# Self-attention of a decoder layer on 64x64 blocks instead of 128x128 blocks

**Profiler page.** How to read it: one execution, slowest core, us unless ns; L and a number is a source line. 1 busy time by engine, 2 the same in 40 slices (tenths; PEclk the granted TensorE clock), 3 DMA queues, 4 the chain that set the end, 5 groups by cost and what they waited for, 6 DMA issues and landing times.

```text
span 367.4 us, 7432 instructions
## 1 busy us (share of the span) xinstructions
PE 338.9 (92%) x2510; PEld 291.9 (79%) x2510; DVE 270.7 (74%) x520; ACT 248.7 (68%) x603; POOL 216.9 (59%) x184
## 2 busy tenths in 40 slices
PE   0988999999999999999999999999868989979896
PEld 0676989999999999999999999999854445467786
DVE  5999967767758676676866767677679999886844
ACT  1566688878787788788778787877642567646540
POOL 8756875775575567566557647657623588862100
PEclk9999999999999999999999999999999999999899
DMA  7780120102012012000200200013500000000002
GB/s 225 173 202 1 29 80 7 29 17 71 0 29 86 0 29 85 1 0 29 86 0 29 86 0 29 3 19 40 58 0 2 0 2 3 3 0 2 0 30 86
DMA packets 22051, 14.38 MB, mean 39 GB/s; under 512 B 10633, under 2 KB 21905, under 8 KB 22033
## 3 DMA queue, kind: packets, MB, share of 16 engines
q1 hardware_dynamic: 22032, 14.14, 15.1%
HBM read 12.04 MB, written 1.05 MB: 36 GB/s over the span
## 4 chain that ended last, share of the span: by engine, by line
PE 67%; DVE 18%; ACT 5%; issue 4%; POOL 4%; DMA 1%; SPq 0%; ACTq 0%; POOLq 0%; DVEq 0%
PE bank L784 20%; PE bank L829 10%; PE bank L845 10%; PE bank L795 7%; PE bank L815 7%; PE bank L804 3%; PE bank L967 3%; PE bank L1001 2%; DVE xn L1100 2%; DVE sin_t L1157 2%; DVE fhm_lo L1366 2%; POOL xprobs L553 1%; ACT expd L632 1%; DVE xsc L1309 1%; DMA xr<-in_x 1%
## 5 line engine op out<-in xcount | busy, mean ns | idle before, releaser
L474 POOL TENSOR_TENSOR qk<-cos_t,sin_t 128x512 f32<-128x512 f32 x64 | 82.5, 1289 | 84.2 <-DVE sin_t L1157 84.2
L632 ACT ACTIVATE expd<-masked,nmax 128x128 f32<-128x128 f32 x128 | 49.9, 391 | 33.9 <-DVE nmax L1168 33.9
L1155 DVE TENSOR_TENSOR cos_t<-bank,cst 128x512 f32<-128x512 f32 x64 | 43.9, 685 | 32.6 <-ACT swapped L624 32.6
L623 ACT ACTIVATE swapped<-bank 64x512 f32<-64x512 f32 x64 | 38.1, 595 | 15.6 <-PE bank L784 14.6
L1157 DVE TENSOR_TENSOR sin_t<-swapped,cst 128x512 f32<-128x512 f32 x64 | 47.8, 747 | 0.0
L784 PE MATMUL bank<-xT_hi,wqk_hi 128*128 128x512 f32 x128 | 43.6, 422 | 1.7 <-DVE cos_t L1155 1.0
L784 PE MATMUL bank<-xT_lo,wqk_hi 128*128 128x512 f32 x128 | 40.5, 398 | 0.0
L784 PE MATMUL bank<-xT_hi,wqk_lo 128*128 128x512 f32 x128 | 40.3, 397 | 0.0
L624 ACT ACTIVATE swapped<-bank 64x512 f32<-64x512 f32 x64 | 37.8, 590 | 0.8
L1188 DVE TENSOR_TENSOR ao_lo<-bank,ao_hi 128x512 fp32r<-128x512 f32 x32 | 22.0, 688 | 20.2 <-ACT ao_hi L653 20.1
L815 PE MATMUL bank<-probsT,vals 128*128 128x128 f32 x256 | 34.1, 276 | 2.9 <-DVE ao_lo L1188 1.4
(11 more groups left out here) (150 smaller groups left out, 798.8 us busy)
## 6 DMA issues: line engine op xcount, KB each, us to landing
w_st<-in_L_attn_w_qkv SPq DMA_DIRECT2D x24, 256.0 KB, 3.5
wo_st<-in_L_attn_w_out SPq DMA_DIRECT2D x8, 256.0 KB, 2.7
xr<-in_x SPq DMA_DIRECT2D x4, 256.0 KB, 3.7
kblk<-kT SPq DMA_DIRECT2D x16, 64.0 KB, 3.2
out<-xn SPq DMA_DIRECT2D x8, 128.0 KB, 1.7
cx<-in_ctx SPq DMA_DIRECT2D x3, 256.0 KB, 6.7
xn<-in_L_ffn_A SPq DMA_DIRECT2D x1, 512.0 KB, 3.9
xn<-in_L_ffn_B SPq DMA_DIRECT2D x2, 256.0 KB, 5.0
```

The source lines that it names most:

```text
L474: pool.tensor_tensor(qk[h][i][:, :], cos_t[i][:, :], sin_t[i][:, :], ALU.add).then_inc(qk_roped[i], 1)
L623: act.activation(swapped[i][0:S, :], bk[S:P, :], ACT.Copy)
L632: i = act.activation(expd[h][:, t, :], masked[h][:, t, :], ACT.Exp, bias=nmax[h][:, t:t + 1], scale=1.0, accum_out=rsum[h][:, t:t + 1])
L1155: dve.tensor_tensor(cos_t[i][:, :].rearrange("p (b n) -> p b n", n=S), bk[:, :].rearrange("p (b n) -> p b n", n=S), cos.unsqueeze(1).to_br ...
```

**Starting point.**

- time, median of 3 runs: 371.29 us (369.32 to 374.6)
- the profiled execution: time: 369.3 us
- the profiled execution: span: 367.4 us
- busy: PE / PEld: 338.9 us (92%) / 291.9 us (79%)
- busy: DVE / ACT / POOL: 270.7 us (74%) / 248.7 us (68%) / 216.9 us (59%)
- chain that ended last, by engine: PE 67%, DVE 18%, ACT 5%, issue 4%, POOL 4%
- the same chain, lines of the change: L795 (scores) 7%, L815 (values) 7%, L804 (transposes) 3%
- granted TensorE clock, mean: 0.995

**Reference program.**

```python
def _L0_attn_ref(x, w_qkv, w_out):          # x (16, 64, 256), w_qkv (256, 6144), w_out (2048, 256)
    HEADS = 16
    HEAD_DIM = 128
    ...
    q = q * cos + _rotate_half(q) * sin
    k = k * cos + _rotate_half(k) * sin
    scores = jnp.einsum('bhid,bhjd->bhij', q, k) * scale
    causal = jnp.tril(jnp.ones((S, S), dtype=bool))
    scores = jnp.where(causal, scores, -jnp.inf)
    attn = jax.nn.softmax(scores, axis=-1)
    out = jnp.einsum('bhij,bhjd->bhid', attn, v)
    out = jnp.transpose(out, (0, 2, 1, 3)).reshape(B, S, -1)
    return out @ w_out
```

**Change tried.** Scores are formed per sequence: eight matmuls of 64x64 in place of four of 128x128. They are written side by side, alternating between output partitions 0 to 63 and 64 to 127, so that a unit's scores fill 128x256 instead of 128x512. Mask, maximum, exponential and normalisation work on 128x256, with the 64-column causal mask that the cross-attention already has. A transpose takes two neighbouring 64-column tiles at once, so there are two per unit instead of four, and the copy out of PSUM is half as long. The product with the values is eight matmuls per unit with 64 rows of values as weights and 64 columns of the transposed probabilities, alternating between rows 0 to 63 and 64 to 127; the two kinds write to two PSUM banks (6 and 7), and the copies out of them put the columns back in order. Bank 7 is also used by the preparing transposes, so waits between the two uses are added in the first and the last turn.

```diff
-        BQ, BK, BS, BT_, BAV, BW0, BW1, BP = bank
+        BQ, BK, BS, BT_, BW0, BW1, BAV, BP = bank
+        AV = (BAV, BP)
+        AV_ORDERED = banks[:, 6 * 512:].rearrange("p (b n) -> p b n", n=512)[:, :, 0:CN // 2].rearrange("p b (a q) -> p a b q", q=S)
+
+        def ordered(tile):
+            return tile[:, :].rearrange("p (a b q) -> p a b q", b=2, q=S)
...
                 pool.tensor_tensor(probs[h][:, :, :], expd[h][:, :, :],
-                                   rrec[h][:, :].unsqueeze(2).to_broadcast([P, CT, P]), ALU.mult).then_inc(probs_done, 1)
+                                   rrec[h][:, :].unsqueeze(2).to_broadcast([P, CT, S]), ALU.mult).then_inc(probs_done, 1)
...
-                act.activation(probsT[:, :, :], BT_[:, :].rearrange("p (t n) -> p t n", t=CT), ACT.Copy).then_inc(probsT_done, 1)
+                act.activation(probsT[:, :, :], BT_[:, 0:CN // 2].rearrange("p (t n) -> p t n", t=CT // 2), ACT.Copy).then_inc(probsT_done, 1)
...
-                act.activation(ao_hi[c][h][:, :], BAV[:, :], ACT.Copy).then_inc(ao_hi_done, 1)
+                act.activation(ordered(ao_hi[c][h]), AV_ORDERED, ACT.Copy).then_inc(ao_hi_done, 1)
...
-                for t in range(CT):
-                    cols = slice(t * P, (t + 1) * P)
-                    mm = pe.matmul(BS[:, cols], qk[h][0][:, cols], qk[h][1][:, cols], start=True, stop=True)
+                for j in range(CT // 2):
+                    for b in range(2):
+                        for t in range(2):
+                            seq = slice((4 * j + 2 * t + b) * S, (4 * j + 2 * t + b + 1) * S)
+                            mm = pe.matmul(BS[t * S:(t + 1) * S, (2 * j + b) * S:(2 * j + b + 1) * S], qk[h][0][:, seq], qk[h][1][:, seq],
+                                           start=True, stop=True)
                 mm.then_inc(scores_done, 1)
...
-                for t in range(CT):
-                    mm = pe.transpose(BT_[:, t * P:(t + 1) * P], probs[h][:, t, :], ident)
+                for j in range(CT // 2):
+                    mm = pe.transpose(BT_[:, j * P:(j + 1) * P], probs[h][:, 2 * j:2 * j + 2, :].rearrange("p b n -> p (b n)"), ident)
                 mm.then_inc(probsT_ps_done, 1)
...
                 if needed(n):
                     pe.wait_ge(ao_lo_done, n)
+                pe.wait_ge(prep_copied, prepared[0])
                 for t in range(CT):
-                    mm = pe.matmul(BAV[:, t * P:(t + 1) * P], vals[c][:, t, h * HD:(h + 1) * HD], probsT[:, t, :], start=True, stop=True)
+                    for b in range(2):
+                        rows = slice(b * S, (b + 1) * S)
+                        mm = pe.matmul(AV[b][:, t * S:(t + 1) * S], vals[c][rows, t, h * HD:(h + 1) * HD],
+                                       probsT[rows, t // 2, (t % 2) * S:(t % 2 + 1) * S], start=True, stop=True)
                 mm.then_inc(av_done, 1)
...
+                if g in (4, 5):
+                    pe.wait_ge(ao_lo_done, g - 3)
+                if g >= 6:
+                    pe.wait_ge(ao_lo_done, (PAIRS - 1) * 4 - 2 + g - 6)
+                prepared[0] = g + 1
...
-                dve.tensor_tensor(masked[h][:, :, :], BS[:, :].rearrange("p (t n) -> p t n", t=CT),
-                                  C("mask").unsqueeze(1).to_broadcast([P, CT, P]), ALU.add).then_inc(mask_done, 1)
+                dve.tensor_tensor(masked[h][:, :, :], BS[:, 0:CT * S].rearrange("p (t n) -> p t n", t=CT),
+                                  C("xmask").unsqueeze(1).to_broadcast([P, CT, S]), ALU.add).then_inc(mask_done, 1)
...
-                dve.tensor_tensor(ao_lo[c][h][:, :], BAV[:, :], ao_hi[c][h][:, :].bitcast(F32), ALU.subtract).then_inc(ao_lo_done, 1)
+                dve.tensor_tensor(ordered(ao_lo[c][h]), AV_ORDERED, ordered(ao_hi[c][h]).bitcast(F32), ALU.subtract).then_inc(ao_lo_done, 1)
```

More of the change, by code:

```diff
@@ L32 @@
 MASK_BANKS = ((4, 5, 7, 4), (4, 5, 7, 4))
-XT_BANKS = (2, 5, 3, 4)
+XT_BANKS = (2, 5, 3, 6)
 EPS = 1e-5
@@ L39 @@
 _at = 0
-for _name, _n in (("ident", P), ("mask", P), ("xmask", S), ("cosq", S), ("sinq", S), ("cosk", S), ("sink", S),
+for _name, _n in (("ident", P), ("xmask", S), ("cosq", S), ("sinq", S), ("cosk", S), ("sink", S),
                   ("xcosq", XD), ("xsinq", XD), ("xcosk", XD), ("xsink", XD), ("first", E)):
@@ L64, in constants @@
     put("ident", np.eye(P))
-    p, j = np.arange(P)[:, None], np.arange(P)[None, :]
-    put("mask", np.where((p // S == j // S) & (j <= p), 0.0, NEG))
-    put("xmask", np.where(np.arange(S)[None, :] <= p % S, 0.0, NEG))
+    put("xmask", np.where(np.arange(S)[None, :] <= np.arange(P)[:, None] % S, 0.0, NEG))
     cos, sin = rope_tables(S, HD)
@@ L97, in sem @@
             return stack.enter_context(nc.semaphore(name))
-        bank = [stack.enter_context(nc.psum_tensor(f"bank{i}", [P, 512], F32)) for i in range(8)]
+        banks = stack.enter_context(nc.psum_tensor("banks", [P, 8 * 512], F32))
+        bank = [banks[:, i * 512:(i + 1) * 512] for i in range(8)]
         cst = sb("cst", [P, CONST_N])
@@ L151, in decoder_kernel @@
         qk = [[sbm(f"qk{h}{i}", [P, CN]) for i in range(2)] for h in range(2)]
-        masked = [sbm(f"masked{h}", [P, CT, P]) for h in range(2)]
+        masked = [sbm(f"masked{h}", [P, CT, S]) for h in range(2)]
         nmax = [sbm(f"nmax{h}", [P, CT]) for h in range(2)]
-        expd = [sbm(f"expd{h}", [P, CT, P]) for h in range(2)]
+        expd = [sbm(f"expd{h}", [P, CT, S]) for h in range(2)]
         rsum = [sbm(f"rsum{h}", [P, CT]) for h in range(2)]
         rrec = [sbm(f"rrec{h}", [P, CT]) for h in range(2)]
-        probs = [sbm(f"probs{h}", [P, CT, P]) for h in range(2)]
-        probsT = sbm("probsT", [P, CT, P])
+        probs = [sbm(f"probs{h}", [P, CT, S]) for h in range(2)]
+        probsT = sbm("probsT", [P, CT // 2, P])
         vals = [sbm(f"vals{c}", [P, CT, 2 * HD]) for c in range(2)]
@@ L847, in project_out @@
                 mm.then_inc(out_done, 1)
+            prepared = [0]
             def prepare(g):
+                if g in (4, 5):
[3 more added lines that the diff above has]
+                prepared[0] = g + 1
                 if g == 0:
@@ L1003, in contract @@
                     mm.then_inc(y_done, 1)
+            pe.wait_ge(ao_lo_done, 4 * PAIRS)
             queries(0)
@@ L1017, in _ @@
                 if w == 0:
-                    pe.wait_ge(ao_lo_done, 4 * PAIRS)
+                    pe.wait_ge(out_added, 2 * PAIRS)
                 if needed(w - 1):
@@ L1045, in _ @@
                 pe.wait_ge(xpT_copied, w + 1)
-                if w == 0:
-                    pe.wait_ge(out_added, 2 * PAIRS)
                 if needed(w):
```

**Predicted.** PE was taken to bound the self-attention loop; savings of 0.44 (scores), 0.18 (transposes) and 0.13 us (values) sum to 0.75 us per unit, 24 us in all, giving 347 us from 371.3, range 338 to 358.

**After the run.** New time over old: 1.0132, so slower.

The changed kernel takes 375.56 us (median of 10 runs, 374.07 to 378.3) against 370.73 us for the kernel before (10 runs): the ratio is 1.0132, with a 95% interval of 1.0094 to 1.017. It is slower by 1.3%, where 6.5% faster had been forecast. The profiled execution was one of the longer ones: 378.41 us, span 376.6 us, mean granted clock 0.968 (0.973 to 0.986 in the others of that set).

The account below looks back on a forecast made before the run.

Parts of the forecast that it names:

- the shorter mask, maximum, exponentials and normalisation: Self-attention softmax: relieves engines that aren't the bound, keeps ACT from becoming it, shortens the pipeline's end by perhaps 1 us.
- scores: Self-attention unit: 16 PE instructions of 64 columns, two column tiles at a time, 0.45 us instead of 0.89, saving 0.44.
- transposes: Self-attention unit: halving the transposes, which take 0.36 us, saves 0.18 us.
- attention times values: Self-attention unit: row tiles with 128-column weights loaded 16 times instead of 8; gain between none and 0.40 us, 0.13 taken.
- The rival named in the prediction: Weight loads pace small matmuls: values +0.64 us, scores -0.17, +0.29 per unit with transposes, 380 us; slower by over 2%: 0.04.
- The added waits: First and last turn of the loop: may cost as much as the perhaps 1 us gained at the pipeline's end.

**Why the prediction was wrong.**

The forecast took PE for the bound of the loop, with the other engines to spare. That was right: PE was busy 208.3 of 210 us before and 209.1 after, and the shorter mask, maximum, exponentials and normalisation on the other engines moved nothing in the loop. A saving of 0.75 us in a unit of 7.7 us was forecast, 24 us in 32 units. What the units showed, in us each:

| term | forecast | measured |
|---|---|---|
| scores | -0.44 | -0.27 |
| transposes | -0.18 | -0.16 |
| attention times values | -0.13 | +0.23 |
| projections beside the tiled groups | 0 | +0.27 |
| sum | -0.75 | +0.07 |

The difference of 0.82 us, times 32 units, is 26 of the 28.6 us by which the time missed. The units gave nothing, then, and that the kernel became slower rather than equal came for the most part around them: in the profiled execution the last part of the experts starts 9.15 us late, of which 2.85 us were lost up to the fifth unit, 1.5 from there to the last one, and 4.8 behind it.

**The main cause, and the step that was missing: a group of tiled matmuls costs time at both of its ends.** The forecast counted each group by the pace inside it and put the way in and out at nothing. Between two groups of full-array matmuls the next weights are loaded ahead (in the kernel before the values' first load starts at 160.53 and their first matmul at 160.65 us); at the ends of a tiled group they are not. The loads of the values begin with the group itself, after PEld has sat idle, and the first load behind the group comes 0.26 us after the last one instead of 0.11. For the values this adds 0.09 us to the projection in front, 0.05 us between the first pair of matmuls and the second, 0.17 us behind the last pair, and 0.04 us to the q and k projection that follows. Together that is 0.35 us a unit, and with the values alone put back to 128x128 matmuls a pair of units became 0.70 us shorter. For the scores it is 0.09, 0.05, 0.10 and 0.05, 0.29 us a unit; with the scores put back as well, the q and k projection took 2.82 us instead of 2.91 and the two transposes 0.14 instead of 0.19. Both sums make 0.64 us a unit, about 20 us in 32 units, the larger part of the miss. The Trainium skill, TensorEngine Tiling (Array Packing), section Key Properties, states that a change of the tiling mode drains TensorE; the trace agrees, at the prices above.

**The values as 64-row tiles: no gain to pay for these ends.** Of the values, a gain between nothing and 0.40 us had been expected, and 0.13 was taken. Their pace did not change at all: a pair of 64-row matmuls followed the one before after 0.112 us, as one full matmul did after 0.111, and it did so with 32, 64 and 128 columns to stream. The two tiles load at the same time and multiply at the same time, but a load of 128 columns takes as long as before, so that streaming fewer columns saves nothing. What was left were the ends, and the group grew from 0.81 to 1.04 us. With the values alone put back (and with them the bank and the waits that the tiles needed) the kernel took 361.3 us, 14.3 less than the changed kernel and 2.65% less than the one before. The Trainium skill, TensorE: Matmul & The Clock Gate, section LDWEIGHTS (loading the stationary operand), says that a load's time goes by its columns P and not by its rows, as P/1.2 ns. From that figure one would estimate 107 ns for 128 columns and 53 for 64; the trace agrees: 0.111 us from load to load of 128 columns with 128 rows and from pair to pair with 64 rows, 0.058 us from pair to pair of 64 columns.

**The scores: the pace was right, the ends were left out.** That column tiles work side by side was read from the cross-attention. Eight pairs at 0.058 us make 0.47 us where eight full matmuls made 0.89, a saving of 0.42 for the 0.44 forecast. The ends took 0.29 of it back, partly in the neighbours: with the scores alone put back in the changed kernel a pair of units became only 0.29 us longer, and the kernel took 380.4 us against 375.6.

**The rival named in the prediction was half right.** It let weight loads set the pace, at 0.09 us for 128 columns and half for 64, and came to 380 us. The loads do set the pace, at 0.111 and 0.058 us, but it laid them one after another, while the two tiles load together: for the values it expected 0.64 us more from the number of loads, and nothing came of that. That its 380 us lies nearer to the measured 375.6 is luck; what made the kernel slower are the ends of the groups, which it left out too. The outcome lies in the stretch within 2%, which had been given a chance of 0.07.

**The added waits had been put at about 1 us, and cost more.** They exist because the row tiles write to a second bank that the preparing transposes also use. In the changed kernel PE sat idle 2.36 us in the first turn and then 1.42 us, the granted clock went from 2.4 to 1.2 GHz behind the first of them, and the fifth unit started 2.85 us late. With nothing but the waits added to the kernel before, it took 379.0 us, 8.0 more, with a half clock behind each of the two waits, 5.5 us lost up to the fifth unit and 1.9 more at the end of the loop. In the profiled execution of the changed kernel a last output projection took 5.27 us at half clock instead of 2.91. The waits alone brought it to 4.03 us, but they are not the only cause: with the values and the waits undone it still took 4.28 us at a half clock.

**What to carry to other kernels.**

Before small matmuls are put side by side in the array, compare the columns that they stream with the columns of their weights. Two row tiles of 64x128 weights came every 0.112 us, as one full matmul did, whether they streamed 32 or 128 columns; column tiles of 64 narrowed the weights, and came every 0.058 us. Then charge each tiled group for its two ends, here 0.29 to 0.35 us in all: a group that saves less than that is a loss. Look at what a smaller operand brings to the softmax and the transposes by itself, since that can be kept: here the half-width softmax and column-tiled scores, with the values left full-size over a zeroed block-diagonal tile, gave 361.3 us. With the scores full-size too, so that little more than the half-width softmax and the two transposes was left, the kernel took 363.8 us; it read only the first half of the scores' columns, so its output is not the attention's. A bank or a buffer that a new layout shares with set-up work can cost more than its wait, when PE's idle time is followed by a lower clock.

**What the runs showed of the hardware that had not been expected.**

- Row tiles load and stream together, and it can be worth nothing: with 32, 64 or 128 columns to stream, a pair of 64-row tiles followed the one before after 0.112 us, and the 16 instructions took 1.01, 1.04 and 1.09 us.
- The weights of a tiled group, and those of the full-array group behind it, were not loaded ahead: 0.35 us for each group of values, 0.29 us for each group of scores. How much of it comes from the second bank that the values write to was not tried alone.
- The spread between runs of one kernel goes with the granted clock. Runs of the kernel before with a mean clock of 0.986 to 0.995 took 368.3 to 371.2 us, those with 0.977 took 374.5 to 374.9. The changed kernel ran at 0.973 to 0.986 in all runs but the profiled one, and its five runs at 0.977 took 375.2 to 378.3, so part of the 1.3% stands for time at the lower clock.
- PE's idle stretches of 2.4 and 3.1 us in the first turn were each followed by a stretch at half clock when the waits were added to a kernel that showed none there without them. The length of the stretch does not decide it alone: a stretch of 1.96 us, with the scores put back in the changed kernel, was followed by a half clock (0.66 from 35 to 40 us), and one of 2.34 us, with the values over half their columns, was not.
- The output projection of the regular units took 2.81 us before and 2.91 in each changed variant whose values were full-size, tiled scores or not. The new order of banks and the shorter softmax beside it are both candidates; neither was tried alone. The kernel before also took 2.91 us for its last output projection (275.50 to 278.41), so the new order of banks is not needed for it. It stays open.
